# Scoring a key block's own queries together with the queries to its right

**Trace summary.** One profiled execution on the slowest core, in us unless ns is written; L12 is line 12 of the kernel. 1 busy time (PEld: TensorE's weight loads), 2 busy tenths in 40 slices (PEclk: granted clock), 3 DMA queues, 4 the chain that ended last, 5 costly groups with the idle time before them and its releaser, 6 DMA issues. The chain is left out here.

```text
span 1073.2 us, 39594 instructions
## 1 busy us (share of the span) xinstructions
PE 1027.0 (96%) x17563; PEld 729.3 (68%) x17563; DVE 437.6 (41%) x1030; ACT 813.8 (76%) x807; POOL 306.6 (29%) x454
## 2 busy tenths in 40 slices
PE   9999899999999999999999999999996389999997
PEld 6555676776676786877766766878685346666665
DVE  5777334452342332235434623324257511111165
ACT  3564799999999999999999999999966164111252
POOL 3333122122121121112221521211330345554433
PEclk9999999999999999999999999999999579999998
DMA  5765312112222111112242121220209245544473
GB/s 193 221 189 170 110 54 78 57 54 78 61 60 58 51 50 44 51 45 75 87 118 61 57 70 51 64 58 16 86 14 313 40 124 169 127 113 111 115 279 133
DMA packets 76558, 104.81 MB, mean 98 GB/s; under 512 B 13774, under 2 KB 62556, under 8 KB 76380
## 3 DMA queue, kind: packets, MB, share of 16 engines
q1 hardware_dynamic: 65852, 87.94, 26.4%
q0 software_dynamic: 6080, 9.06, 4.1%
q10 hardware_dynamic: 4448, 5.19, 1.6%
HBM read 66.49 MB, written 31.48 MB: 91 GB/s over the span
## 5 line engine op out<-in xcount | busy, mean ns | idle before, releaser
L1021 ACT ACTIVATE prob<-ps 128x1536 f32<-128x1536 f32 (+5 forms) x489 | 662.2, 1515 | 16.7 <-PE ps L977 15.1
L977 PE MATMUL ps<-q_stack,k_stack 99*32 99x128 bf16 (+17 forms) x8949 | 460.1, 294 | 4.6 <-ACT prob L1021 3.0
L1001 PE MATMUL ps<-prob,v_head 128*32 128x128 f32 (+7 forms) x7288 | 457.6, 338 | 1.7 <-issue 1.7
L977 PEld LDWEIGHTS ps<-q_stack,k_stack 123*32 123x32 bf16 (+4 forms) x8949 | 269.7, 96 | 130.0 <-ACT prob L1021 69.3
L1001 PEld LDWEIGHTS ps<-prob,v_head 128*32 128x32 f32 x7288 | 283.7, 109 | 53.9 <-issue 8.4
L1031 POOL TENSOR_TENSOR prob<-prob,near_bias 128x128 f32<-128x128 f32 x256 | 127.0, 500 | 520.3 <-ACT prob L1021 520.3
L1031 DVE TENSOR_TENSOR prob<-prob,near_bias 128x128 f32<-128x128 f32 x256 | 81.9, 327 | 421.0 <-ACT prob L1021 421.0
L1049 DVE RECIPROCAL o_rec<-o_den 128x128 f32<-128x128 f32 x128 | 113.8, 925 | 0.7
L1726 PE MATMUL ps<-xeT,w 128*128 128x512 f32 x224 | 100.0, 604 | 0.8 <-ACT xeT L1757 0.7
L1803 ACT ACTIVATE hT<-ps 128x512 f32<-128x512 f32 x28 | 16.7, 596 | 110.4 <-PE ps L1726 99.4
L1740 PE MATMUL ps<-w,hT 128*128 128x256 f32 x448 | 99.6, 384 | 0.0
(11 more groups left out here) (173 smaller groups left out, 613.3 us busy)
## 6 DMA issues: line engine op xcount, KB each, us to landing
qk_parts<-split SPq DMA_DIRECT2D x32, 384.0 KB, 3.2
w<-L_ffn_experts_inter_dram SPq DMA_DIRECT2D x7, 1024.0 KB
w<-n_L_ffn_experts_out_dram SPq DMA_DIRECT2D x7, 1024.0 KB
q_stack<-qk_parts SPq DMA_DIRECT2D x31, 192.0 KB
k_stack<-qk_parts SPq DMA_DIRECT2D x31, 192.0 KB
z_rows<-v SPq DMA_DIRECT2D x8, 516.0 KB, 10.0
heads<-o_out SPq DMA_DIRECT2D x128, 32.0 KB, 2.5
v<-in_L_attn_x_dram SPq DMA_DIRECT2D x8, 512.0 KB, 6.0
```

What stands on the lines that cost most here:

```text
L977: mm = pe.matmul(ps[k:k + keys, SLOT_BANKS * (c % 2) + bank, col:col + z - a], k_st[n % STACKS][0:rows, kb * P + k:kb * P + k + keys], q_s ...
L1001: mm = pe.matmul(ps[32 * g:32 * g + 32, 6 + n % 2, column:column + width * times], vh[n % 2][:, kb, :], moving, start=(n, g) not in begun, ...
L1021: act.activation(prob[:, c % RING, 0:at + z - a], ps[:, bank:bank + SLOT_BANKS, :].rearrange("p c n -> p (c n)")[:, 0:at + z - a], ACT.Exp ...
```

**Timings so far.**

- median of 3 runs: 1075.12 us (1073.6 to 1075.43)
- profiled execution: 1074.98 us, span 1073.2 us
- TensorE busy (matmul): 1027.0 us, 96%
- ScalarE busy: 813.8 us, 76%
- VectorE busy: 437.6 us, 41%
- GpSimd busy: 306.6 us, 29%
- granted TensorE clock, mean: 0.977
- first and last exponential of the attention start at: 114.8 and 790.7 us

**Reference program.**

```python
scores = einsum('bqhd,bkhd->bhqk', q, k) / sqrt(16)
bias   = -abs(pos[None, :] - pos[:, None])              # -|key - query|
scores = scores + slopes[None, :, None, None] * bias    # slope(h) = 2 ** (-h / 2)
probs  = softmax(scores, axis=-1)
out    = einsum('bhqk,bkhd->bqhd', probs, v)
```

**Change tried.** For heads 2 to 15 the block's own queries are no longer a piece of their own: they are scored with the rows of the right side (slope x (key - query)), in one matmul with the queries to the right of them as far as the bank goes. For those heads the table near then corrects only where that sign is wrong: it is exp(-slope x 2 x max(key - query, 0)), one where the sign was right. For heads 2 and 3 that factor is too small for one float, so it is made with 1 x instead of 2 x and multiplied twice, the second after waiting for the first. The distances for the two tables are made by two more VectorE instructions at the start, for which ScalarE now waits. The general program gets its old tables back by 14 exponentials of its own.

```diff
+ONE_SIDED, ONE_SIDED_ONCE = 2, 4
...
 def score_cuts(piece):
...
-    ends = {a, z} | {c for c in (k0, k0 + P) if a < c < z}
+    one_sided = ITEMS[n][1] >= ONE_SIDED
+    ends = {a, z} | {c for c in ((k0,) if one_sided else (k0, k0 + P)) if a < c < z}
     ends |= {a - at + n * CH for n in range(1, SLOT_BANKS) if a < a - at + n * CH < z}
     ends = sorted(ends)
-    return [(ROWS_LEFT if e <= k0 else ROWS_RIGHT if s >= k0 + P else ROWS_DIAG, s, e, at + s - a) for s, e in zip(ends, ends[1:])]
+    return [(ROWS_LEFT if e <= k0 else ROWS_RIGHT if s >= k0 + P or one_sided else ROWS_DIAG, s, e, at + s - a)
+            for s, e in zip(ends, ends[1:])]
...
+def near_times(h):
+    return 2 if ONE_SIDED <= h < ONE_SIDED_ONCE else 1
...
+        behind = [sb(f"behind{times}", [P, P], F32) for times in range(2)]
...
             def near_rows(first, count):
                 for h in range(first, first + count):
-                    act.activation(near[:, h, :], dist[:, :], ACT.Exp, scale=nslope[:, h:h + 1])
+                    apart = dist if h < ONE_SIDED else behind[int(h >= ONE_SIDED_ONCE)]
+                    act.activation(near[:, h, :], apart[:, :], ACT.Exp, scale=nslope[:, h:h + 1])
...
-            act.wait_ge(dist_done, 3)
+            act.wait_ge(dist_done, 5)
...
+            for times in range(2):
+                dve.tensor_scalar(behind[times][:, :], near[:, 0, :], -1.0 - times, 0.0, ALU.mult, ALU.max)\
+                   .then_inc(dist_done, 1)
...
+        count = OWN_DONE[odd][c - 1] if c else 0
         for h, at in own_blocks(c, odd):
             here = prob[:, c % RING, at:at + P]
-            eng.tensor_tensor(here, here, near[:, h, :], ALU.mult).then_inc(done, 1)
+            for time in range(near_times(h)):
+                if time:
+                    eng.wait_ge(done, count)
+                eng.tensor_tensor(here, here, near[:, h, :], ALU.mult).then_inc(done, 1)
+                count += 1
```

More of the change, by code:

```diff
@@ L221 @@
 DIVIDE = divide_plan()
-OWN_DONE = [list(itertools.accumulate(len(own_blocks(c, odd)) for c in range(CHUNK_COUNT))) for odd in range(2)]
+def near_times(h):
+    return 2 if ONE_SIDED <= h < ONE_SIDED_ONCE else 1
+OWN_DONE = [list(itertools.accumulate(sum(near_times(h) for h, at in own_blocks(c, odd)) for c in range(CHUNK_COUNT)))
+            for odd in range(2)]
 def chunk_tiles(ch):
@@ L890, in attention_programs @@
     o_ready = sem("o_ready")
-    hold = sem("attn_hold")
+    near_both = sem("near_both_sides")
     o_stored = [sem(f"o_stored{b}") for b in range(B)]
@@ L1174, in general_scalar @@
     def general_scalar(act):
+        for h in range(ONE_SIDED, H):
+            act.activation(near[:, h, :], dist[:, :], ACT.Exp, scale=nslope[:, h:h + 1]).then_inc(near_both, 1)
         act.sem_inc(expd, 2 * CHUNKS)
@@ L1193, in general_vector @@
             dve.sem_inc(o_stored[b], 64)
+        dve.wait_ge(near_both, H - ONE_SIDED)
         with dve.Fori(0, H) as h:
@@ L1234, in general_vector @@
                 dve.wait_ge(o_read, h * 2 + b + 3)
-                dve.sem_inc(hold, 1)
+                dve.sem_inc(near_both, 1)
                 divide(dve, h * 2 + b)
```

**Estimate beforehand.** The prediction took ScalarE to bound the kernel where the change acts; its only paying term, shorter breaks at heads 2 to 4, was 16 x 0.16 = 2.6 us, giving 1072.5 us, range 1069.5 to 1076.0.

**Effect.** Change in run time: -0.26%.

The changed kernel takes 1071.64 us (1069.68 to 1072.81, 12 runs) beside 1073.74 us (1072.70 to 1076.95, 12 runs) for the kernel before on the same chips: ratio 0.9974, 95% interval 0.9965 to 0.9983. The profiled execution took 1069.68 us with a span of 1067.9 us, 5.3 us less than the one of before. The profiled pair lies further apart than the medians, which differ by 2.1 us: the profiled run of the changed kernel is as fast as any of its 12.

A forecast was written before the change was run, and what follows sets the result against it.

The forecast's parts named there:

- ScalarE sets the pace: In the attention, ScalarE's exponentials set the time: 114 ran without a gap in heads 13 to 15 and 5 to 7.
- 1,100 fewer strip matmuls: Some 1,000 of 8,949 score matmuls removed, mostly in strip heads; TensorE only waits longer for ScalarE, so worth nothing.
- ScalarE's breaks at heads 2 to 4: Idle 0.25 to 0.42 us after pairs of exponentials; sixteen breaks shrink 0.1 to 0.2 us each, 2.6 us in all.
- half of a merged matmul's 0.14 us: Heads 2 to 4: a 128-column own matmul joined to its right neighbour saves its separate load and start, perhaps half.
- the second multiplications and the tables: Heads 2 and 3: 16 us GpSimd, 11 us VectorE, beside the path; tables at the start well under 1 us.

The follow-up runs named there:

- run 508: Not a follow-up run but a count: in all three traces with the stop TensorE had run 508 to 511 recorded instructions since the packet ahead began.

**Why the prediction was right or wrong.**

The forecast was 1072.5 us, 2.6 us below the 1075.12 us known then; measured were 1071.64 us beside 1073.74 us, 2.1 us less (1.8 to 3.8 us by the interval). So the time and the direction came out, but by luck: the sum put all of it on a step that failed. **The main cause of the measured gain is a stop of TensorE that the change happened to remove:** in the kernel before, TensorE stood 2.01 us near 768 us, in the last items of the attention, and ScalarE with it (2.13 us). With every matmul as before and only a burst of four row loads (512 KB each) taken apart, the last 109 exponentials of the attention took 146.56 us for 148.89 us, and the kernel 1070.84 us beside 1075.06 us. That the stop is a wait for instructions whose fetch came late behind that burst is the reading that fits every trace best; what decides whether a fetch in the burst is late stays open. The merging of score matmuls by itself is worth about 0.8 us in the traces, all of it in the heads that are scored in strips.

- **That ScalarE sets the pace, and that 1,100 fewer strip matmuls would buy little: right in the main, too strict in "nothing".** Some chunks of the strip heads waited for scores after all. Merging heads 5 to 15 alone took a stretch of 132 exponentials (heads 5 to 7 and 13 to 15 of the first batch and what follows) from 178.91 to 179.01 us (four traces) to 178.52 us, and the last 109 exponentials from 146.56 us (no stop, nothing merged) to 146.19 us: about 0.8 us where nothing had been put.
- **That ScalarE's breaks at heads 2 to 4 shrink by 0.16 us each, 2.6 us in all: this is the step that failed.** The waits of 0.25 and 0.42 us became 0.23 and 0.44 us, also with those heads alone merged. The two stretches with all these breaks, both batches, went from 313.10 to 312.68 us, 0.4 us, and even that isn't sure: over the traces without these heads merged they are 313.05 to 313.14 us, with them merged 312.68, 312.81, 313.34 and 313.49 us, the last two with a new wait of 0.63 and 0.77 us of ScalarE at head 10. The estimate took half of a merged matmul's 0.14 us as saved and put it on the path. But such a break ends after a turn with two chunks' worth of value matmuls (48 of them in 1.8 us) and then the next scores, and one to three merges in that turn hardly move its end; this is read off the rows and no run tried it.
- **That the second multiplications and the tables cost nothing: right.** Leaving the second multiplication out gave 1071.86 us, ratio 0.9967, beside 0.9974 for the whole change. The two table instructions alone gave 1.0007 (0.9992 to 1.0021).
- **What was missing: a stop outside of the arithmetic, tied to the place in the instruction stream and to the burst of loads.** The trace before had the 2.13 us wait, but it wasn't looked for: the breaks were read over the first batch alone and doubled, and the stop is in the second. Both traces whose TensorE stream is that of before and whose loads are in a burst show it, after the same exponential (2.13 and 1.94 us). It is gone without 2,330 TensorE instructions (the change), without 220 (heads 2 to 4 alone), and with the stream whole but the 2 MB of loads apart, where the instruction packet began at 764.6 us and not at 767.8 us. With 178 instructions put back into the changed kernel it returned at the same place in the attention, 1.31 us of it, though that run was 11 us slower, as the added matmuls themselves slowed the chunks ahead. In all three traces with the stop TensorE had run 508 to 511 recorded instructions since the packet ahead began. Against a simple rule stands the run with heads 2 to 4 alone merged: its packet began at 764.6 us in the midst of the same burst and was not late.

The Trainium skill, "Runtime: NRT & Kernel Launch", section "Instruction fetch mechanics", says that each engine's instructions are streamed in blocks of 16 KiB, 256 instructions, over a DMA queue of its own, the next block while the current one runs. The profiles agree: 141 instruction packets carry 2.31 MB on that queue, 16.4 KB each, and 132 with 2,330 instructions fewer on TensorE. That section of the Trainium skill calls the cost of crossing a block mostly hidden; here it was, except for one packet that came late in a burst at 330 to 390 GB/s, where the measurement decides: 2.0 us of a standing engine.

Three terms of the profiled difference, 5.3 us, are scatter. The first 24 exponentials took 34.62 us before and 33.41 us after, but 34.90 us with the strips merged, 33.52 us with none merged and 33.05 us in two others of the changed stream. TensorE's granted clock over 116 to 123 us was 0.55 in the 34.90 us case and 1.00 in both of 33.05 us; before and after it was 0.76 in both, but the low time began 4.1 us after the first exponential before, when value matmuls were about to start, and 1.5 us after it in the changed kernel. The first exponential starts between 113.93 and 115.34 us. And what follows the attention, 282.21 us before and 281.14 us after, lies between 281.1 and 284.1 us over nine traces, in no order.

What stays open, besides what makes a packet late, is a matter of size. Spreading the loads brought 4.2 us in the timed runs of the kernel before and 2.3 us in its trace. In the changed kernel, which has no stop, it went with a ratio of 0.9952 (0.9937 to 0.9966) where 0.9974 (0.9965 to 0.9983) had been measured in other runs with the loads in a burst. So spreading may bring some 2 us by another way, which was not found, and only one trace of each was taken. And the timed runs put the merging at 0.6 us with overlapping intervals, where the traces have 0.8 us.

**What to carry to other kernels.**

A change that removes a thousand small instructions from an engine that isn't the limit can still move the time, as it shifts the place of every later instruction in the stream; look for a wait put down to "issue" while a large load is running before crediting the arithmetic. Don't issue megabytes of loads in one burst beside an engine that eats some 50 instructions per microsecond: spread over the chunks that need them, the loads cost nothing here and brought at least as much (ratio 0.9963, 0.9950 to 0.9975) as the change studied (0.9974, 0.9965 to 0.9983). And read breaks over the whole run, not over one of two batches that look alike.

**What the runs showed of the hardware.**

- An instruction packet began 9.9 us after the one ahead of it when 2 MB of loads at 330 to 390 GB/s had been queued, and 6.9 us after it with the same loads issued apart; in the first case TensorE stood for 2.0 us. With added matmuls that slowed the chunks ahead the packet came 10 us after the one ahead and TensorE stood for 1.3 us. The gap alone is no sign: in the changed kernel 8.8 us passed between two packets and nothing stopped.
- A strip matmul of 32 keys issued a second time onto the same output delayed the scores by mostly 0.1 to 0.2 us per chunk: the time from one exponential to the next went from 1.33 to 1.41 or 1.52 us. So a stream in which ScalarE hardly waited (13.4 us in all) had next to no slack on TensorE.
- TensorE's granted clock fell to 0.50, 1.2 for 2.4 GHz, soon after the short idle times at the start of the attention (TensorE busy 0.65 of 2 us from 112 us on, kernel before) in seven of nine traces, and not in two of nearly the same program (one of them with 0.49 of 2 us busy). The first 24 exponentials took 33.05 us at the full clock throughout, 33.4 to 34.6 us in the four traces with about 3.4 us at the lower one, and 34.8 to 34.9 us in the three with about 6.8 us of it.
